# A mixture-of-experts transformer on one core: the choice of tokens for the first half of the batches moves into the last turns of the layers before it

**Profiler page.** The page is one execution under the profiler, slowest core; times in us unless marked ns, Lnnn a source line. Parts: engine busy times, 40 slices in busy tenths (PEclk is TensorE's granted clock), DMA queues, the critical chain, the costliest instruction groups (busy, mean ns, idle before and its releaser), DMA issues. The chain is left out here.

```text
span 1597.7 us, 36798 instructions
## 1 busy us (share of the span) xinstructions
PE 1397.2 (87%) x11900; PEld 942.8 (59%) x11900; DVE 1233.7 (77%) x3023; ACT 1140.5 (71%) x2375; POOL 855.7 (54%) x1140
## 2 busy tenths in 40 slices
PE   5999869999999999988992599999967719999998
PEld 2455434444444444434441599999944308999997
DVE  5777588888888888847875699777778667987775
ACT  5888537778777787766884487787747607788785
POOL 4688735444544454444433787677413207767762
PEclk9999959999999999998996799999979959999998
DMA  6022211111111111100104423222201142333322
GB/s 165 31 74 82 82 37 43 43 43 44 41 41 43 45 40 42 26 3 14 41 27 152 117 57 72 54 52 54 53 5 49 47 114 59 72 67 76 88 66 49
DMA packets 127670, 92.28 MB, mean 58 GB/s; under 512 B 18800, under 2 KB 121008, under 8 KB 127536
## 3 DMA queue, kind: packets, MB, share of 16 engines
q1 hardware_dynamic: 110128, 69.53, 15.5%
q0 software_dynamic: 17408, 20.99, 7.0%
HBM read 55.33 MB, written 35.13 MB: 57 GB/s over the span
## 5 line engine op out<-in xcount | busy, mean ns | idle before, releaser
L850 DVE TENSOR_REDUCE negmax<-s 128x2 f32<-128x1024 f32 (+3 forms) x384 | 389.2, 1044 | 55.0 <-PE s L835 47.1
L1064 ACT ACTIVATE at_p<-at_x_ps 128x512 f32<-128x512 f32 x640 | 355.2, 596 | 100.3 <-PE at_x_ps L948 95.7
L1464 POOL DMA_INDIRECT e_x_in<-xn,rows x256 | 266.5, 1041 | 158.6 <-issue 72.9
L1119 POOL TENSOR_SCALAR_AFFINE_SELECT at_p<-at_p 128x256 f32<-128x256 f32 (+1 forms) x448 | 191.3, 441 | 244.6 <-ACT at_p L1064 244.6
L948 PE MATMUL at_x_ps<-qr,kr 50*128 50x512 bf16 (+3 forms) x1024 | 221.0, 303 | 20.4 <-ACT at_p L1064 11.5
L1618 DVE TENSOR_TENSOR e_hid_lo<-e_hid,e_hid_hi 128x512 fp32r<-128x512 f32 x256 | 173.3, 690 | 62.9 <-ACT e_hid_hi L1580 61.9
L829 PE MATMUL s<-kr,qr 48*128 48x512 bf16 (+3 forms) x1024 | 176.6, 310 | 9.9 <-DVE negmax L850 7.3
L1579 ACT ACTIVATE e_hid<-e_h_ps 128x512 f32<-128x512 f32 x256 | 155.5, 607 | 31.9 <-PE e_h_ps L1510 31.9
L964 PE MATMUL at_o_ps<-at_p,at_va 128*32 128x512 f32 (+3 forms) x2048 | 178.1, 443 | 0.0
L948 PEld LDWEIGHTS at_x_ps<-qr,kr 50*128 50x128 bf16 x1024 | 66.4, 94 | 156.8 <-ACT at_p L1064 143.3
L1510 PE MATMUL e_h_ps<-e_x_hi,w_hi 128*128 128x256 f32 x512 | 156.5, 306 | 0.2 <-ACT e_hid_hi L1580 0.2
(11 more groups left out here) (231 smaller groups left out, 3293.3 us busy)
## 6 DMA issues: line engine op xcount, KB each, us to landing
sums<-xres SPq DMA_DIRECT2D x32, 256.0 KB
xres<-sums SPq DMA_DIRECT2D x32, 256.0 KB, 3.1
qr<-q_parts SPq DMA_DIRECT2D x128, 48.0 KB
kr<-k_parts SPq DMA_DIRECT2D x128, 48.0 KB
xres<-in_x_dram SPq DMA_DIRECT2D x8, 512.0 KB, 8.3
qr<-q_parts SPq DMA_DIRECT2D x128, 32.0 KB
xn<-m_n_xhat SPq DMA_DIRECT2D x16, 256.0 KB, 2.3
e_x_in<-xn,rows POOLq DMA_INDIRECT x256, 2.6
```

The costliest lines, as they stand in the source:

```text
L850: self.nc.vector.tensor_reduce(out, scored, AX.X, ALU.max, negate=True).then_inc(self.s_read, 1)
L1064: a.activation(p_sb[g % 2][:, i, :], x_ps[i % 2][:], ACT.Exp, scale=SCALE).then_inc(x_read, 1)
L1119: sel = gp.affine_select(out=part, in_=part, compare_op=ALU.is_ge, fill=0.0, base=0, pattern=[[0, n] for n in part.shape[1:-1]] + [[1, P]] ...
L1464: nc.gpsimd.indirect_dma_start(out=x_in[k][u][:], out_offset=None, in_=xn_dram, in_offset=bass.IndirectOffsetOnAxis(ap=rows[:, at:at + 1], ...
```

**Old kernel.**

| | before |
|---|---|
| median of 3 runs | 1599.35 us (1598.38 to 1602.92) |
| profiled execution | 1599.63 us, span 1597.7 us |
| PE / DVE / ACT / POOL busy | 1397.2 / 1233.7 / 1140.5 / 855.7 us |
| PE busy in 780 to 800 us (gate layer's turns) | 19.30 of 20 us; DVE 15.31, ACT 15.59, POOL 8.54 |
| PE busy in 831 to 912 us (gate layer's end, choice, start of the experts) | 35.84 of 81 us; DVE 47.83 |
| PE busy in 1279 to 1320 us (scan layer's scores, choice) | 5.63 of 41 us; DVE 27.93 |

**Task.**

```python
def _L1_ffn_ref(x, gate_w, w1, w2):
    k = int(2.0 * t / e)                                   # 128 of 512 tokens
    scores = jnp.einsum('ntd,ed->nte', x, gate_w)          # x is layer-normed
    probs = jax.nn.softmax(scores, axis=-1)                # over 8 experts
    g, m = jax.lax.top_k(probs.transpose(0, 2, 1), k)      # each expert picks its tokens
    xin = x[batch_idx, m]
    h = jax.nn.gelu(jnp.einsum('nekd,edf->nekf', xin, w1), approximate=False)
    h = jnp.einsum('nekf,efd->nekd', h, w2)
    return zeros.at[batch_idx, m].add(g[..., None] * h)
```

**Modification.** The block of the choice is gone. In the gate layer and in the scan layer the scores of the first eight batches are copied as soon as their turn has collected them. In the turn whose middle stage is the seventh of eight, TensorE transposes them, VectorE and ScalarE run the softmax for that half, TensorE transposes the probabilities, and VectorE runs the first pieces of the choice: 6 in that turn and 15 in the next in the gate layer, 9 in the last middle turn in the scan layer. The rest (26 and 38 pieces) runs after the last turn, while the last scores are made. The second half's softmax moves to the start of the experts layer. The split of the weights runs in the eight first turns of the gate layer, two tiles a turn, over a ring of four raw tiles instead of sixteen; the residual copies are issued behind each turn's store of the normed rows. In the gate layer the loops of ScalarE, GpSimd, VectorE and SyncE are now unrolled.

```diff
-            gate = Gate(nc, t, s, h, probs, r_ps[2], xt_ps[0])
-            xn_out = [s(f"xn_out{b}") for b in range(W)]
+            gate = Gate(nc, s, h, choice, r_ps[2])
+            first, second = gate.first, gate.second
+            CHOOSE, RUSH, LAST = TURNS - 2, 6, 21
+            xn_out, kept = [s(f"xn_out{b}") for b in range(W)], [s(f"rows_kept{b}") for b in range(W)]
+
+            RING, PER = 4, 2
+            TILES = [(j, e) for j in range(len(weights)) for e in range(E)]
+            raw, raw_in = [t(f"raw{r}", [P, F], F32) for r in range(RING)], [s(f"raw{r}_in") for r in range(RING)]
+            hi_done, lo_done = s("w_hi_done"), s("w_lo_done")
+            parts_of = lambda x: [h[f"w{TILES[x][0] + 1}_{n}"][:, TILES[x][1]] for n in ("hi", "lo")]
...
+                        sp.dma_start(*kept_rows(sum_dram, xres, i * W + b)).then_inc(kept[b], 16)
+
+                def load_weights(x):
+                    j, e = TILES[x]
+                    after(sp, lo_done, x - RING + 1)
+                    sp.dma_start(raw[x % RING][:], weights[j][:, e]).then_inc(raw_in[x % RING], 16)
...
-                    with sp.Fori(0, TURNS) as i:
-                        second_norm(i)
+                    for x in range(RING):
+                        load_weights(x)
+                    for n in range(TURNS + 2):
+                        if n >= 2:
+                            second_norm(n - 2)
+                        for x in range(RING + n * PER, min(RING + (n + 1) * PER, len(TILES))):
+                            load_weights(x)
...
+                        if not qkv and head == CHOOSE + 1:
+
+                            pe.wait_ge(first.filled if b else first.lessened, 1)
...
+                    if middle == CHOOSE:
+                        pe.wait_ge(first.copied, 1)
+                        pe.wait_ge(s_read, CHOOSE * W + W)
+                        first.turn_scores(pe, s_ps[0])
                     if middle is not None:
                         channels(middle)
+                    if middle == CHOOSE:
+                        first.turn_probs(pe, s_ps[1])
...
-                    gate.turn(pe)
+                    first.turn_tables(pe, xt_ps[0])
...
+                    if not qkv and middle == CHOOSE:
+                        first.exponent(act)
...
+                    if not qkv and ahead is not None:
+                        for x in range(ahead * PER, (ahead + 1) * PER):
+                            act.wait_ge(raw_in[x % RING], x // RING * 16 + 16)
+                            a.activation(parts_of(x)[0], raw[x % RING][:], ACT.Copy).then_inc(hi_done, 1)
...
+                    if not qkv and ahead is not None:
+                        for x in range(ahead * PER, (ahead + 1) * PER):
+                            hi, lo = parts_of(x)
+                            pool.wait_ge(hi_done, x + 1)
+                            g.tensor_tensor(lo, raw[x % RING][:], hi.bitcast(F32), ALU.subtract).then_inc(lo_done, 1)
...
+                else:
+                    unrolled(turn)
+                    pool.wait_ge(lo_done, len(TILES))
...
+                    if not qkv and middle == CHOOSE:
+                        first.lessen(dve, s_ps[0])
+                        first.normalise(dve)
+                        first.fill(dve, s_ps[1])
+                        first.pieces(dve, 0, RUSH)
+                    if not qkv and middle == CHOOSE + 1:
+                        first.pieces(dve, RUSH, LAST)
...
+                    if not qkv and head == CHOOSE:
+                        gate.copy(dve, first)
...
-                    gate.softmax(dve)
+                    unrolled(turn)
+                    first.pieces(dve, LAST, PIECES)
+                    first.order(dve)
+                    gate.copy(dve, second)
+                    first.compare(dve, xt_ps[0])
+                    first.place(dve)
...
-                first.turn_probs(pe, pps[0], probs).then_inc(turned, 1)
-                second.turn_probs(pe, pps[1], probs).then_inc(turned, 1)
-                first.turn_tables(pe, tps)
-
-            @block.vector
-            def _(dve):
-                dve.wait_ge(turned, 1)
-                first.fill(dve, pps[0][:, 0:LT])
-                for x in range(PIECES):
-                    first.piece(dve, x)
-                first.order(dve)
-                dve.wait_ge(turned, 2)
-                second.fill(dve, pps[1][:, 0:LT])
-                first.compare(dve, tps)
-                first.place(dve)
-    return second
...
-            for n in range(NB):
-                sp.dma_start(of_batch(n), in_chunks(n)).then_inc(sums_set, 16)
-
-        second = choose_tokens(nc, sem, h, probs, choice, name, keep_rows, weights)
...
+        second = Pick(nc, sem, h, choice, f"{name}_second", 1)
...
-        LOTS = [2, 2, 2, 3, 2, 2, 1, 2]
+        LOTS = [[0, 0, 3, 3, 2, 3, 2, 2]] + [[2, 2, 2, 3, 2, 2, 1, 2]] * (PICKING - 1)
+        TURN_PROBS_AT = 1
...
-                    if (i, k) == (0, BY_DMA[0]):
-                        pool.wait_ge(sums_set, NB * 16)
...
+                    if isinstance(i, int) and (i, k) == (0, TURN_PROBS_AT):
+                        second.turn_probs(pe, o_ps)
...
+                second.turn_scores(pe, o_ps)
...
+                second.exponent(act)
...
+                    if (i, k) == (0, TURN_PROBS_AT):
+                        second.fill(dve, o_ps)
...
+                second.lessen(dve, o_ps)
+                second.normalise(dve)
...
+                    if middle == CHOOSE:
+                        pe.wait_ge(first.copied, 1)
+                        first.turn_scores(pe, pick_ps)
...
+                    if middle == CHOOSE:
+                        first.turn_probs(pe, pick_ps)
...
+                    if middle == CHOOSE:
+                        first.exponent(act)
...
+                    if middle == CHOOSE:
+                        first.lessen(dve, pick_ps)
+                        first.normalise(dve)
+                    if middle == CHOOSE + 1:
+                        first.fill(dve, pick_ps)
+                        first.pieces(dve, 0, LAST)
...
+                    if ahead == CHOOSE + 1:
+                        gate.copy(dve, first)
...
+                first.pieces(dve, LAST, PIECES)
+                first.order(dve)
+                gate.copy(dve, second)
+                first.compare(dve, pick_ps)
+                first.place(dve)
...
+    def lessen(self, dve, bank):
+        v, c = self.nc.vector, self.choice
+        scores = bank[:].rearrange("p (r y x e) -> p y r x e", y=HALVES, x=2, e=E)[:, self.half]
+        dve.wait_ge(self.scores_turned, 1)
+        v.tensor_reduce(c.mx[:], scores, AX.X, ALU.max).then_inc(self.maxed, 1)
+        dve.wait_ge(self.maxed, 1)
+        v.tensor_tensor(c.each[:], scores, c.mx[:].unsqueeze(3).to_broadcast([P, C * GROUPS, 2, E]), ALU.subtract).then_inc(self.lessened, 1)
+
+    def exponent(self, act):
         act.wait_ge(self.lessened, 1)
-        self.nc.scalar.activation(self.each, self.each, ACT.Exp).then_inc(self.exp_done, 1)
-
-    def softmax(self, dve):
-        v = self.nc.vector
-        dve.wait_ge(self.scored, NB)
-        v.tensor_copy(self.scores[:], self.bank[:]).then_inc(self.copied, 1)
-        dve.wait_ge(self.turned, 1)
-        scores = self.spare[:].rearrange("p (r e) -> p r e", e=E)
-        v.tensor_reduce(self.mx[:], scores, AX.X, ALU.max).then_inc(self.maxed, 1)
-        dve.wait_ge(self.maxed, 1)
-        v.tensor_tensor(self.each, scores, self.mx[:].unsqueeze(2).to_broadcast([P, C * NB, E]), ALU.subtract).then_inc(self.lessened, 1)
+        self.nc.scalar.activation(self.choice.each[:], self.choice.each[:], ACT.Exp).then_inc(self.exp_done, 1)
+
+    def normalise(self, dve):
+        v, c = self.nc.vector, self.choice
         dve.wait_ge(self.exp_done, 1)
-        v.tensor_reduce(self.den[:], self.each, AX.X, ALU.add).then_inc(self.summed, 1)
+        v.tensor_reduce(c.den[:], c.each[:], AX.X, ALU.add).then_inc(self.summed, 1)
         dve.wait_ge(self.summed, 1)
-        v.reciprocal(self.rden[:], self.den[:]).then_inc(self.inverted, 1)
+        v.reciprocal(c.rden[:], c.den[:]).then_inc(self.inverted, 1)
         dve.wait_ge(self.inverted, 1)
-        for half in range(HALVES):
-            of_half = lambda x: x.rearrange("p (r y x) e -> p y r x e", y=HALVES, x=2)[:, half]
-            v.tensor_tensor(self.probs[:, half].rearrange("p c (r x e) -> p (c r) x e", x=2, e=E), of_half(self.each),
-                            of_half(self.rden[:].unsqueeze(2)).to_broadcast([P, C * GROUPS, 2, E]), ALU.mult).then_inc(self.probs_done, 1)
-        dve.wait_ge(self.probs_done, HALVES)
+        v.tensor_tensor(c.probs[:].rearrange("p c (r x e) -> p (c r) x e", x=2, e=E), c.each[:],
+                        c.rden[:].unsqueeze(3).to_broadcast([P, C * GROUPS, 2, E]), ALU.mult).then_inc(self.probs_done, 1)
+
+    def turn_probs(self, pe, out):
+        pe.wait_ge(self.probs_done, 1)
+        for c in range(C // 2):
```

(178 more changed lines are left out.)

95 lines of the change are left out of this document (9 added, 86 removed).

**Predicted.** VectorE alone was taken to set the end from a layer's last moments to the experts' first product. Net of what the turns give back, about 10 us less in the gate layer and 11 in the scan layer, together 21: 1578 us, range 1565 to 1592.

**After the run.** Faster: a run takes 1.5% less time than it did.

The changed kernel takes 1574.59 us (median of four runs, 1573.78 to 1577.86), the kernel before 1598.99 us (1598.38 to 1602.92): 24.4 us less, ratio 0.9846 with a 95% interval of 0.9825 to 0.9867. The forecast was 1578, faster. The profiled execution has a span of 1571.7 us against 1597.7.

A forecast was written before the change was run, and what follows sets the result against it.

The forecast's parts named there:

- these two stretches: VectorE from a layer's last moments to the experts' first product: 26.7 us less in the gate layer, 20.4 in the scan layer.
- the second half's softmax hides behind the gather: At the experts' start: the second half's softmax, moved there, is hidden behind the gather; no size of its own given.
- The weights' split: Gate layer, ScalarE: two tiles of 0.63 us each lengthen a turn by 1.3 us; six full turns make 8.
- The wait for the first raw tiles: Gate layer: waiting for the first raw tiles gives back 3 us.
- The seventh gate turn: TensorE's channels of that turn wait for the scores' copy and transposes, about 6 us by estimate.
- The scan layer's weave: ScalarE waits for the softmax ahead of the last head, about 5 us; nine pieces (4) precede the last residual add.
- the net in the gate layer: Gate layer, the shorter stretch less what the turns give back: about 10 us less.
- From there to the scan layer's first product: Scan layer, the shorter stretch less what the turns give back: net 11 us less.
- The strongest way to the other side: GpSimd's split half stretches each gate turn 4 us, woven softmax costs 10 us a layer: 1606 us; slower had chance 0.07.

**Why the prediction was right about the direction and where its terms were off.**

The main cause of the 24.4 us is that VectorE's serial choice of tokens, which had a stretch of its own behind each layer, now starts without a wait and is partly done before. From the last moments of the layer (VectorE's mean and variance for its last norm) to the experts' first product the trace shows 49.7 us before and 22.4 after in the gate layer (the second MLP), 48.9 and 27.7 in the scan layer, 48.5 us less in all. More than half of that needs no piece of the choice inside the turns: with the first half's softmax and all its pieces put behind the last turn, the gate layer's stretch took 35.7 us and, in another run, the scan layer's 35.5, so 14.0 and 13.4 us less than before. In the gate layer the traces show where these 14.0 come from: VectorE's wait of 9.35 us for the last scores is gone, and the way over copy, transposes and softmax to the fill takes 3.6 us for half of the batches, whose scores were copied earlier, where it took 8.3 for all. No run tells these two apart. About half of the 48.5 us is given back in the turns of the two layers: the forecast of 1578 us rested on the same account and came out 3.4 us above the 1574.6 measured.

The forecast was 26.7 and 20.4 us less for these two stretches, from 0.46 us for a piece, with 26 and 38 of the 47 pieces (the max, max_index and match_replace of 16 rounds) left behind the turns; measured were 27.3 and 21.2. That step held. So did the step that the second half's softmax hides behind the gather at the experts' start: from the row tables to the first product pass 7.1 us (874.75 to 881.86) against 6.4 before (889.41 to 895.80), 0.7 more, and TensorE's first transpose there waits for the gather.

What the turns give back was told in four terms, with unequal luck.

- The weights' split, forecast at 1.3 us for each of six turns, 8 us, is the step that missed: the five turns between the first and the sixth residual add grew by 3.7 us in all, 0.1 in the first, 1.0 in the second and 0.9 in each of the other three (15.84 us where it was 14.95). The sixth of the six turns is the seventh turn, which carries the softmax; there ScalarE stood idle for 3.61 us behind its two splits and the exponent, so they cost nothing beside the weave. So both the count and the price were too high. The two splits do stand on ScalarE's path in a full turn, as forecast, but their price was taken from rows of single instructions, 0.63 us each. In a row of the engine's own work each takes 0.52 (from 816.18 to 817.22 for two), and 0.14 us of the old turn was slack: from the start of the norm ahead to the next start ScalarE takes 3.08 us now (813.10 to 816.18) and took 3.22 before (806.65 to 809.87). Two times 0.52 less 0.14 is the 0.9 measured. The kernel with the split moved out of these turns measured 75.3 us for the same five (75.9 before the change), which shows that the split with its loads, and neither the residual copies nor the unrolled loops, made them longer. The Trainium skill's page "ScalarE: Activation LUTs", section "What ACT_TABLE_LOAD costs", states that back-to-back ACTIVATEs overlap by about 93 ns. The trace agrees within 0.02 us, with 0.63 us alone and 0.52 in a row.
- The wait for the first raw tiles was forecast at 3 us. ScalarE waited 6.01 us for the first tile, its first copy came 3.0 us later than before, and the first residual add 3.6 later.
- The seventh gate turn was forecast to be 6 us longer, as TensorE waits for the scores' copy and transposes; it was 6.4 us longer, with a wait of 4.3 us of TensorE for that copy. The wait was named rightly; the 6 us were an estimate from no row, so that the size came so close is in part luck.
- The scan layer's weave was forecast at 9 us; the last two turns were 11.0 us longer. The cause named, ScalarE in program order waiting for the softmax, is there as a wait of 5.3 us, but TensorE too waits 4.0 us for the copy of the scores, which VectorE makes only behind the norm of the batches that enter the pipeline next. The forecast had no term for that wait.

The waits in the scan layer between 1232 and 1264 us, longest first, are the source of that (who waited for whom, us in total, times, longest); TensorE, then ScalarE:

```profile
PE sc_pick_ps L284 <- DVE scores L279: 4.0, 1, 4.0
...
ACT each L297 <- DVE each L293: 5.3, 1, 5.3
```

So the net in the gate layer was 13.9 us less, not 10, nearly all of the difference from the split (the first product comes at 881.86 instead of 895.80). From there to the scan layer's first product the net was 10.8 less, where 11 was forecast: there a stretch 0.8 us better than forecast and a weave 2.0 us worse partly cancel, which is luck and not a step well told. The profiled executions differ by another 1.3 us behind that, 26.0 in all, the medians by 24.4.

The strongest way to the other side, with GpSimd's half of the split stretching each gate turn by 4 us, did not come (its terms, put in place of those of the forecast, add up to about 1603 us rather than the 1606 given). GpSimd's two subtractions are followed by its bias add without a gap, and the bias add ends at 805.99, 13.2 us ahead of the residual add at 819.22 that needs it:

```profile
801.04 2.50 POOL L839 TENSOR_TENSOR w_lo<-m_raw,w_hi 128x512 fp32r<-128x512 f32 x2 [6.24 <-ACT w_hi L772]
803.48 2.51 POOL L823 TENSOR_TENSOR xres<-xres,yrow 128x512 f32<-128x512 f32 x2
```

What the weave of softmax and pieces into the turns is worth by itself differs by layer. With the gate layer's first-half softmax and all its pieces put behind the last turn the kernel took 1581.6 us, 7.0 more: that layer had two waits of 4.55 and 6.67 us on VectorE for the pieces to fill, so 13.4 us behind the last residual add were bought with 5.3 us of longer turns. With the scan layer unwoven in the same way it took 1573.31 us, no more than the 1574.59 of the changed kernel: there 8.1 us behind the last add cost 9.5 us of turns. The turn that carries the softmax grew alike in both layers, by 6.4 us in the gate layer and 6.7 in the scan layer (17.95 us where it was 11.29). The turn behind it took 15 pieces in the gate layer and grew by none; in the scan layer it took nine and grew by 4.4 us (11.43 where it was 7.05). In that layer the gain comes from the pieces that start at once behind the last moments, in the former wait of 9.34 us for the scores, and from the shorter way to them, now that only half of the softmax stands between. And with the split in the idle time of the last turns it took 1565.92 us: the 7.3 us that the gate turns gave back to it (3.6 at the start, 3.7 in the turns) were no necessary price, and in its trace the experts' first product came 7.4 us earlier.

**What to carry to other kernels.**

Serial work behind a loop can be priced by the stretch from the loop's last input to the next stage's first product, which came within 1 us here. Look first at what stands behind the loop: with the pieces starting at once and half of the softmax left for later, the two stretches were 14.0 and 13.4 us shorter without a piece in the loop. Moving part of the work into the loop paid here only where its engine had waits, and the price was that other engines, in their program order, waited for the moved work: the same kind of weave won 7 us in a layer with 11 us of such waits and nothing in one with little more than 2. The two layers differ in more than their waits, so that is a rule of thumb from two cases. When small work is added to an engine that begins each turn without idle time, count the distance between starts in a row of instructions, not the length of one alone, leave out the turns in which that engine waits anyway, and look for a place in the turns that fill and drain the pipeline.

**What the runs showed of the hardware.**

The load of another activation table cost what its row says and no more: in the scan layer's turn behind the woven exponent, between a copy and the first sigmoid, the timeline of ScalarE in the changed kernel has only the load.

```profile
1248.96 0.58 ACT L1807 ACTIVATE sc_ts<-sc_tf_ps 64x512 f32<-64x512 f32 x1
...
1249.55 1.28 ACT L1808 ACT_TABLE_LOAD   x1
1250.84 0.59 ACT L1808 ACTIVATE sc_fg<-sc_tf_ps 64x512 f32<-64x512 f32 x1
```

The Trainium skill's page "ScalarE: Activation LUTs", section "What ACT_TABLE_LOAD costs", gives 1283 ns for the load and about 1380 ns of drain, 2.66 us for a switch. Here it is 1.30 us, from 1249.54, where the copy ends, to 1250.84, and the measurement decides.

A multiplication of VectorE, both of whose inputs lie in SBUF, took 1.17 us in the gate layer, where GpSimd's subtractions (two SBUF inputs as well) ran from 832.72 to 835.23, and 0.43 in the scan layer, where GpSimd was idle from 1240.63 to 1256.88:

```profile
834.34 1.17 DVE L306 TENSOR_TENSOR probs<-each,rden 128x256 f32<-128x256 f32 x1
...
1245.76 0.43 DVE L306 TENSOR_TENSOR probs<-each,rden 128x256 f32<-128x256 f32 x1
```

It ended 0.28 us after them. With the split moved into that turn it took 1.28 us, beside six subtractions that began at 825.49, 0.28 us ahead of it; with the softmax put behind the gate layer's last turn, where GpSimd was idle, it took 0.42. The Trainium skill's page "SBUF — State Buffer", section "SBUF: two separate sides", says that such a VectorE instruction and one of GpSimd that reads SBUF take turns at a shared pair of ports, each for its whole length. The four rows are in keeping with that, though no run here took GpSimd's work away and left everything else in its place.
